# A third product divided once more in a Winograd-form matmul chain, with the product order and buffers that it needs

**Trace summary.** One profiled execution on the slowest core, in us unless ns is written; L12 is line 12 of the kernel. 1 busy time (PEld: TensorE's weight loads), 2 busy tenths in 40 slices (PEclk: granted clock), 3 DMA queues, 4 the chain that ended last, 5 costly groups with the idle time before them and its releaser, 6 DMA issues.

```text
span 3591.1 us, 48720 instructions; the slowest of 8 cores (3542.6 to 3591.1 us)
## 1 busy us (share of the span) xinstructions
PE 3496.9 (97%) x18880; PEld 1849.2 (51%) x18880; DVE 2097.0 (58%) x2268; ACT 299.8 (8%) x359; POOL 196.6 (5%) x371
## 2 busy tenths in 40 slices
PE   5999999999999999999999999999999999989998
PEld 3445555555555555555555555555444444434443
DVE  5466766666666676666555576666433333336665
ACT  4100000000000000000000000000000000001111
POOL 1000000000000000000000000000000011110000
PEclk8889999999999999999999999999999999999999
DMA  8556777777777777676566555657576789999997
GB/s 236 101 114 140 148 151 147 156 156 150 145 149 149 150 148 146 148 151 136 105 110 115 109 107 111 132 118 187 123 164 155 190 132 166 155 204 227 247 237 214
DMA packets 133266, 550.47 MB, mean 153 GB/s; under 512 B 16944, under 2 KB 44464, under 8 KB 102960
## 3 DMA queue, kind: packets, MB, share of 16 engines
q0 software_dynamic: 47808, 320.89, 52.1%
q1 hardware_dynamic: 83072, 198.28, 18.2%
q10 hardware_dynamic: 2160, 28.18, 2.5%
HBM read 764.42 MB, written 86.97 MB: 237 GB/s over the span
## 4 chain that ended last, share of the span: by engine, by line
PE 92%; DMA 6%; DVE 1%; issue 1%; ACT 0%; POOL 0%; DVEq 0%; SPq 0%; POOLq 0%; ACTq 0%
PE pr L529 66%; PE prc L561 16%; PE prc L529 9%; DMA wh<-wd 3%; DMA xs<-x 1%; DMA wb<-wm 0%; DMA mkb<-mask 0%; DVE bns L829 0%; ACT xn L698 0%; PE prc L523 0%; ACT xop L708 0%; ACT d L726 0%; DVE wh L884 0%; DVE d L1107 0%; DVE d L1100 0%
## 5 line engine op out<-in xcount | busy, mean ns | idle before, releaser
L529 PE MATMUL pr<-xop,wh 128*128 128x512 f16 x6848 | 1523.9, 382 | 1.4 <-ACT xop L708 1.4
L529 PEld LDWEIGHTS pr<-xop,wh 128*128 128x128 f16 x6848 | 674.1, 98 | 787.7 <-issue 55.5
L529 PE MATMUL pr<-hop,wh 128*128 128x512 bf16 x3440 | 757.6, 381 | 29.9 <-DMA wh<-wd 28.8
L884 DVE TENSOR_TENSOR wh<-wh,wh 128x4096 f16<-128x4096 f16 (+2 forms) x264 | 581.4, 2203 | 64.7 <-DMA wh<-wd 51.5
L529 PEld LDWEIGHTS pr<-hop,wh 128*128 128x128 f16 x3440 | 337.3, 98 | 442.4 <-issue 42.2
L529 PE MATMUL prc<-hop,wh 128*128 128x512 bf16 x1376 | 304.8, 379 | 0.0
L529 PE MATMUL pr<-xop,wb 128*128 128x512 f16 x1280 | 281.9, 379 | 0.1
L561 PE MATMUL prc<-xop,wh 128*128 128x256 f16 x1968 | 242.7, 273 | 0.2 <-DVE u L975 0.2
L529 PEld LDWEIGHTS prc<-hop,wh 128*128 128x128 f16 x1376 | 134.7, 98 | 162.3
L561 PEld LDWEIGHTS prc<-xop,wh 128*128 128x128 f16 x1968 | 190.7, 98 | 43.2 <-issue 1.0
L1055 DVE TENSOR_REDUCE red<-mkb 128x32 f32<-128x1024 int32 x128 | 152.7, 1214 | 91.4 <-DMA mkb<-mask 91.4
(11 more groups left out here) (112 smaller groups left out, 2212.0 us busy)
## 6 DMA issues: line engine op xcount, KB each, us to landing
wh<-wgu POOLq DMA_DIRECT2D x172, 1024.0 KB, 10.0
mkb<-mask SPq DMA_DIRECT2D x128, 512.0 KB, 7.0
wh<-wd POOLq DMA_DIRECT2D x64, 896.0 KB, 9.8
wb<-wm POOLq DMA_DIRECT2D x32, 1024.0 KB, 10.2
wh<-wd POOLq DMA_DIRECT2D x32, 960.0 KB, 12.9
hT<-hx SPq DMA_DIRECT2D x43, 640.0 KB, 7.5
hop<-hT ACTq DMA_DIRECT2D x10, 1792.0 KB, 18.0
xs<-x SPq DMA_DIRECT2D x16, 1024.0 KB, 30.5
```

What stands on the lines that cost most here:

```text
L529: ins = te.matmul(ps[:, m * 512:(m + 1) * 512], w[:, (m * kt + k) * 128:(m * kt + k + 1) * 128], x[:, k * 512:(k + 1) * 512], start=(first ...
L884: ve.tensor_tensor(dst[:, 0:kt * 256], a[:, 0:kt * 256], b[:, 0:kt * 256], op).then_inc(s, 1)
```

**Old kernel.**

| what | value |
|---|---|
| time, median of 3 runs | 3599.99 us (3597.2 lowest) |
| profiled execution | 3592.71 us |
| its span, slowest core (all cores) | 3591.1 us (3542.6 to 3591.1) |
| TensorE busy | 3496.9 us, 97% |
| VectorE busy | 2097.0 us, 58% |
| ScalarE / GpSimd busy | 299.8 us / 196.6 us |
| DMA | 550.47 MB, mean 153 GB/s |
| chain that ended last | PE 92%, DMA 6%, DVE 1%, issue 1% |

**Reference program.**

```python
xn = layernorm(x)                                   # x: 4 x 2048 x 4096, float32
block = mask.reshape(128, 32, 128, 32).sum((1, 3)) > 0
s = einsum('bsk,nk->bsn', xn, weight * repeat(block))       # 4096 x 4096
g = einsum('th,ih->ti', xn, w_gate) * s_gate        # w_gate, w_up: 11008 x 4096, int32
u = einsum('th,ih->ti', xn, w_up) * s_up
f = einsum('ti,hi->th', silu(g) * u, w_down) * s_down       # 4096 x 11008
out = x + s * silu(f)
```

**Modification.** P6 = S2 T2 is divided as well in groups 2 to 50, and the order is P1 P6 P2 P7 P5 P3 P4, so that an undivided product follows each divided one (P4's last piece now lies between the halves of the next group's P1). The T2 quarters take 12 KB a partition. For this the separate silu and c22 buffers go (silu of gate is written to u2 and to pB, half of c22 into PSUM), the h store is cut in two, and the mask comes in 256 pieces of 128 x 512, seven a group in groups 2 to 38. The T1 operand of the first down pass, which lies over the T2 quarters, is loaded in the last masked group instead of four groups earlier. S3 of a gate/up group is made at the end of the group before; in a masked group it stays at the group's start. The order of the output blocks and of the partial sums follows the new order of the products.

```diff
 PROD = (("A11", "B11"), ("S2", "T2"), ("A12", "B21"), ("S3", "T3"),
-        ("S1", "T1"), ("A22", "T4"), ("S4", "B22"))
-P1, P6, P2, P7, P5, P4, P3 = range(7)
+        ("S1", "T1"), ("S4", "B22"), ("A22", "T4"))
+P1, P6, P2, P7, P5, P3, P4 = range(7)
+DEEP = (P6, P7, P4)
+OUTS = (0, 1, 3, 2)
...
-    return 2 * (n - 2) + (1 if q == P4 else 0)
+    return 3 * (n - 2) + DEEP.index(q)
...
+                    if deep(m):
+                        gp.wait_ge(pq, 4 * dno(m, P6) + 4)
                     w_load(n, "A21")
...
-                    product(pA, wslot(n, "A11"), operand("B11"), kt, True)
...
+                    half(pA, w, x, kt, True, 0)
+                    if deep(n - 1):
+                        quarter_end(n - 1, P4)
+                    half(pA, w, x, kt, True, 1).then_inc(pt, 1)
+
+                    if deep(n):
+                        quarters(n, P6)
+                    else:
...
+                        product(pB, wslot(n, "S2"), operand("T2"), kt, True)
...
-                    product(pA, wslot(n, "A12"), operand("B21"), kt, False)
...
+                    half(pA, w, x, kt, False, 0)
+                    if deep(n):
+                        quarter_end(n, P6)
+                    half(pA, w, x, kt, False, 1).then_inc(pt, 1)
...
                     if kd == "gu":
+                        sc.wait_ge(v_12, n)
+                        silu_cols(u2, u2, sgc, 2 * n, a_12)
                         sc.wait_ge(pt, pt_at(n, P2))
-                        sc.wait_ge(v_hb, n)
-                        silu_cols(sl, pA, sgc, 2 * n, a_11)
+                        silu_cols(pB, pA, sgc, 2 * n, a_11)
...
+                    if n == N_DN0 - 1:
+                        x_loads(n, P6, "T1")
...
+                    if deep(n - 1):
+                        o21 = so[2] if pk == "mk" else u3
+                        e3(n - 1, P4, u3)
...
+                        e4(n - 1, P4, o21)
+                        s2(n)
+                        if deep(n):
+                            q1(n, P6)
+                        e5(n - 1, P4, o21, v_21)
+                        if deep(n):
+                            q2(n, P6)
...
+                    if n >= 2 and pk == "gu":
+                        h_a(n - 1, 0)
+                        h_a(n - 1, 1)
+                        if n == 2:
+                            token_quarters("T4", P4, 8)
+                        h_diff(n - 1)
                     if kd == "mk":
                         mask_mul(n, "A12", v_m12)
...
+                    if kd == "mk" or n == N_DN0:
+                        s3(n)
...
                     if deep(n):
+                        q3(n, P6)
                         mask_reds(n, 0)
+                        e1(n, P6, u2)
+                        e2(n, P6, u2)
+                        q4(n, P6)
+                        e3(n, P6, u2)
+                        e4(n, P6, u2)
                         mask_reds(n, 1)
+                        s4(n)
                         q1(n, P7)
-                        q23(n, P7)
...
+                        e5(n, P6, u2, v_u2)
+                        q2(n, P7)
+                        q3(n, P7)
                         mask_reds(n, 2)
```

More of the change, by code:

```diff
@@ L179, in build_nc @@
         u3 = f4("u3", 4096)
[L180 to L186, removed]
+        c22b = at("c22b", AC + 8192, 512, F32)
+        hy = c22b[:, :].bitcast(BF16)
+        hx = at("hx", AC + 10240, 1536, BF16)
+        mkb = [at(f"mkb{i}", AC + 13312 + 2048 * i, 512, I32) for i in range(2)]
+        me = [at(f"me{i}", AC + 13312 + 2048 * i, 512, I32) for i in range(2)]
+        so = [at(f"so{i}", AC + o, 1024, BF16) for i, o in enumerate((8192, 13312, 8192, 10240))]
         qah, qbh = at("qah", AC + 29696, 1024, F16), at("qbh", AC + 31744, 1024, F16)
         qab, qbb = at("qab", AC + 29696, 1024, BF16), at("qbb", AC + 31744, 1024, BF16)
-        tq = {r: [at(f"tq{r}{i}", AC + 33792 + 12288 * k + 4096 * i, 2048, F16) for i in range(3)]
-              for k, r in enumerate(("T3", "T4"))}
+        tq = {r: [at(f"tq{r}{i}", AC + o + 4096 * i, 2048, F16) for i in range(3)]
+              for r, o in (("T2", 17408), ("T3", 33792), ("T4", 46080))}
         sgc = at("sgcol", AC + 58368, 2 * NGU, F32)
@@ L213, in build_nc @@
         du3 = f4("du3", 8192)
[L214 to L219, removed]
+        d11 = f4("d11", 29696)
+        d22 = f4("d22", 33792)
+        d21 = f4("d21", 37888)
+        prb = [f4(f"prb{i}", 15360 + 4096 * i) for i in range(3)]
+        xrb = [f4(f"xrb{i}", 41984 + 4096 * i) for i in range(2)]
+        srb = [at("srb0", AC + 27648, 1024, BF16), at("srb1", AC + 50176, 1024, BF16)]
         top.enter_context(nc.sbuf_tensor("arena", [128, (base - nc.sbuf_base) + AC + 61024], mybir.dt.uint8))
@@ L315, in _ @@
                     h_store(n - 1)
[L316 to L322, removed]
+                    if 2 <= n <= 38:
+                        for i in range(7 * (n - 2) + 2, min(7 * (n - 2) + 9, 256)):
+                            mask_piece(i)
+                    if n == 40:
                         sy.wait_ge(v_bm, 1)
@@ L349, in _ @@
                 for n in range(N_MK0, N_DN0):
-                    if n == N_MK0:
-                        me_load(2)
-                    elif N_MK0 + 2 <= n < N_DN0 - 1:
+                    if N_MK0 < n < N_DN0 - 1:
                         me_load(n - N_MK0 + 1)
-                    for i in range(4):
+                    for i in OUTS:
                         s_store(n, i)
@@ L358, in o_store @@
                     p, g = dpass(n), dgrp(n)
-                    if n == NG - 1 and i == 3:
-                        src = du2[n % 2]
-                        for m, s in ((0, o_lh), (1, o_sem(n, 3)[0])):
+                    if n == NG - 1 and i == 2:
+                        src = d21
+                        for m, s in ((0, o_lh), (1, o_sem(n, 2)[0])):
                             sy.wait_ge(v_lf, m + 1)
-                            sy.dma_start(d_out[g, 3][:, m * 512:(m + 1) * 512],
+                            sy.dma_start(d_out[g, 2][:, m * 512:(m + 1) * 512],
                                          src[:, m * 512:(m + 1) * 512]).then_inc(s, 16)
@@ L399, in _ @@
                 for n in range(N_DN0, NG):
-                    for i in range(4):
+                    for j, i in enumerate(OUTS):
                         o_store(n, i)
-                        q = 4 * (n - N_DN0) + i
+                        q = 4 * (n - N_DN0) + j
                         if q == 61:
@@ L569, in quarters @@
                     d = dno(n, q)
-                    w = wslot(n, "S3" if q == P7 else "A22")
-                    r = "T3" if q == P7 else "T4"
+                    w = wslot(n, PROD[q][0])
+                    r = PROD[q][1]
                     x, tt1, tt2, tt4 = xop[XSLOT[r]], *tq[r]
                     a11, a12, a21, a22 = (w[:, i * 1024:(i + 1) * 1024] for i in range(4))
+                    if q == P6:
+                        a21 = wslot(n, "A11")[:, 0:1024]
                     if n == 2:
-                        te.wait_ge(v_tq, 4 if q == P7 else 8)
-                    if q == P7:
+                        te.wait_ge(v_tq, 4 * DEEP.index(q) + 4)
+                    if q == P6:
+                        te.wait_ge(v_s2, n)
+                    elif q == P7:
                         te.wait_ge(v_s3, n)
@@ L633, in _ @@
                         te.wait_ge(a_11, n)
-                    product(pA, wslot(n, "A11"), operand("B11"), kt, True)
[L636 to L639, removed]
-                    else:
-                        te.wait_ge(v_12, n - 1)
-                    product(pB, wslot(n, "S2"), operand("T2"), kt, True)
+                    w, x = wslot(n, "A11"), operand("B11")
+                    half(pA, w, x, kt, True, 0)
[4 more added lines that the diff above has]
+                        quarters(n, P6)
+                    else:
+                        te.wait_ge(v_s2, n)
+                        if n == 1:
+                            te.wait_ge(v_t, 3)
+                            te.wait_ge(v_ha, 1)
+                        else:
+                            te.wait_ge(v_12, n - 1)
+                        product(pB, wslot(n, "S2"), operand("T2"), kt, True)
                     if kd == "mk":
@@ L648, in _ @@
                     te.wait_ge(a_p1, n)
-                    product(pA, wslot(n, "A12"), operand("B21"), kt, False)
+                    w, x = wslot(n, "A12"), operand("B21")
+                    half(pA, w, x, kt, False, 0)
+                    if deep(n):
+                        quarter_end(n, P6)
+                    half(pA, w, x, kt, False, 1).then_inc(pt, 1)
                     if deep(n):
@@ L662, in _ @@
                     te.wait_ge(v_s1, n)
-                    te.wait_ge(v_u2, n)
+                    if deep(n):
+                        te.wait_ge(v_12, n - 1)
+                        te.wait_ge(v_ha, min(n, NGU))
+                    else:
+                        te.wait_ge(v_u2, n)
```

(131 more changed lines are left out.)

313 lines of the change are left out of this document (144 added, 169 removed).

**Predicted.** TensorE was taken to bound the kernel where the change acts. 3600 - 39 + 6 + 14 + 5 = 3586 us, lowered to 3580 us for slack counted twice; range 3556 to 3606 us.

**Outcome.** Run time went up by 1.9%.

The change makes the kernel slower: 3660.5, 3663.4 and 3680.3 us against 3597.2 and 3600.0 us before, a ratio of 1.019 (95% interval 1.012 to 1.026). The profiled execution took 3680.25 us; its slowest core, shown here, has a span of 3678.7 us, the eight cores lie between 3585.9 and 3678.7 us (before: 3542.6 to 3591.1).

What follows compares the result with a forecast made beforehand.

Steps and rivals of the forecast that it cites:

- The step that failed: Gate/up groups: VectorE's chain of about 6.7 us against TensorE's 6.9 us of other work; waits 6 us in all.
- The saving: Gate/up stage: dividing S2 T2 takes 0.79 us out of each of 49 groups (2 to 50), 39 us.
- The masked groups: Eight masked groups: VectorE's chain 8.4 us, wait 1.5 us, a few tenths at A22 T4; 14 us in all.
- The turn to the down stage: Turn to down stage: T1 operand (1.8 MB) no longer loaded ahead, beside weight loads already waited for; 5 us more.
- The down passes: Down groups: they keep their products, and gain or lose little.
- The route to the other side: Every gate/up group waits 0.7 us at two handovers (R's additions, pA), taking back 57 us, ending near 3618 us.

**Why the prediction was wrong.**

The forecast was 3580 us (3556 to 3606), from 39 us saved and 25 us given back. Measured were 3660.5 to 3680.3 us, 1.9% slower than before.

**The main cause** is the new handling of the mask, and not the work that the third divided product adds. Space for the T2 quarters was taken from the two mask buffers, so the mask comes in 256 pieces of 256 KB instead of 128 of 512 KB, seven a group. Two buffers and seven pieces in 46 us leave a load at most 2/7 x 46 = 13.1 us on average, and as placed as little as about 7 us. A piece landed after 7.1 us in the median and up to 15.9. VectorE, which takes its work in program order here, stood 142 us for mask pieces on the slowest core with the additions that TensorE needs behind them. TensorE waited 62.9 us in groups 2 to 38 (mean of the cores) against 2.0 before, and these groups took 56.4 us more than before, where about 23 less were forecast (a saving of 36 x 0.79 = 28 us, less 36 x 0.15 = 5 us of waits). With the mask loads alone left out, the kernel took 3560.8 to 3591.3 us, level with the one before (ratio 0.9997), and the same 36 groups took 1669.1 instead of 1744.6 us. With all loads kept and two of the seven reductions moved, it took 3600 and 3612 us, and VectorE did not wait for the mask at all. So the loads and the places of the reductions are shown as the cause; how the loss divides between the smaller pieces as such and the slack that the third divided product used up is not.

**The step that failed**: the forecast put down "one mask piece" among VectorE's work of a handover (from the divided A22 T4 to the next divided S2 T2) as its reduction alone, and otherwise left the mask as it was. It never asked when the piece's load could be issued and how long it takes. It took 6.7 us of VectorE's chain against 6.9 us of TensorE's other work and forecast 0.1 to 0.2 us of waiting a group. For the chain without load waits that is right: in the run without mask loads most groups took 45.97 us, 13 of them, in which a row of mask blocks is closed by a transpose at the first, sixth or seventh reduction, 46.4 to 47.1, and the 36 of them 46.2 on average once the 6.5 us of the start-up at group 2 are taken off, 0.2 us above a group free of waits. With the mask loads a group took 2.5 us more than one free of waits (48.46 - 45.97), 1.7 of it waits of TensorE. The warning stood in the profile before: the mask reduction had 91.4 us of idle time ahead of it, all for its DMA, at twice the piece and four instead of seven a group (VectorE by form, 200 to 2200 us):

```profile
L1055 DVE TENSOR_REDUCE red<-mkb 128x32 f32<-128x1024 int32 x127 | 151.5, 1214 | 91.4 <-DMA mkb<-mask 91.4
```

I left that row unread because TensorE did not wait there. All of these waits stood at one reduction of the four, for which a load had 4.0 us; in the changed kernel they stood at three of seven, though none of these had less than 6.7 us. So the shortest time alone does not tell what TensorE loses.

**A size that I would have had wrong had I asked**: half a piece does not land in half the time. The median from issue to landing was 7.0 us with 512 KB and 7.1 with 256 KB in the changed kernel, 2.7 at the least; with the reductions moved the same 256 KB took 5.3. I read this as a piece waiting for the transfers beside it, the 1 MB weight loads above all, more than for its own. This agrees with the Trainium skill, "DMA: Bandwidth & Descriptors", section "Issuing engines are not separate DMA queues": transfers started by different engines run on the same 16 DMA engines and interleave. Here the piece issued 0.5 us behind the weight load, from another engine's queue, took 13.48 us.

**The saving** was right: a divided product costs 6.1 instead of 6.9 us. A group without waits took 45.97 us in the run without mask loads, against 46.76 before.

**The masked groups** came out close to the forecast of 14 us of waits. A wait of 1.5 us at the first addition of S2 T2 was expected in each, from 8.4 us of VectorE's chain; measured were 3.6 us in the first of the eight groups and 1.2 to 1.6 in the others, 12.8 in all, and 2.0 us in eight waits at the second additions. The kernel before had 4.2 us of other waits there (mean of the cores), behind a late block of the masked weight, which are gone.

**The turn to the down stage**: 5 us more were expected, as T1 is loaded later. Measured were 1.9 us more: TensorE waited 5.8 us at the turn (mean of the cores, 2.2 to 9.8), against 3.9 before. On the slowest core it stood 7.2 us for the first addition of the last A22 T4, with VectorE 5.0 us for a weight block and then 3.3 us for the down operand ahead of it; before it stood 4.5 us for a weight block. Of the 28.8 us of waits for weights that the forecast pointed to, only these 4.5 were at this turn. Down pass 1 itself took 340.2 us against 343.1. Together groups 42 to 51 rose by 7.3 us: TensorE's waits rose from 8.0 to 20.6 us, less 9 x 0.79 = 7.1 us saved, which leaves about 2 us without a name.

**The down passes** were expected to stay as they are. Pass 3 rose by 10.4 us. The new product order puts the closing operations of C12, which wait for a load of x, ahead of the next group's S2. With these operations moved behind S2, the pass took 324.0 us; with them in their place it took 332.7, and 328.3 and 330.3 in the two runs that changed only the mask. The forecast had followed the products' order there, and not what VectorE does between two of them.

**The route to the other side** was named with the wrong cause. 3618 us by 0.7 us at each of two handovers in every group needed VectorE's or ScalarE's own work to be late; that cost under 5 us of waits (250 to 2060 us) when no mask load was late.

**The clock** took a part that the forecast had at zero. In groups 2 to 38 the cores spent 29 us on average at 1.2 GHz (6.8 to 51.2 us), mostly right behind waits of TensorE of 1.9 to 4.7 us; half of it, 14.5 us, is lost time by my estimate. Before, seven of the eight cores had none there. It is within the 56.4 us and the spread of the cores, and goes with its cause: without mask loads it was 3.4 us on seven cores and 6.8 on one. Cores 0 and 1 also ran 50 to 61 us at a granted clock of 0.81 near the start of this stretch, but in the kernel before as well as after, so that is no part of the difference.

What stays open: of the 35 us that the moved reductions did not give back, 26 are waits of TensorE, most of them behind late weight blocks; why the weights are late there and were not in the kernel before is not shown. The kernel with a third mask buffer, or with pieces of the old size beside the third divided product, was not tried, since no space for it is left beside the T2 quarters.

**What to carry to other kernels.**

When buffers shrink to make room, work out for each load the time from the release of its buffer to the use of its data, and set it against the landings in the profile, the slow ones too, and not against the bytes: with two buffers and k pieces a period, no order gives all loads more than 2/k of the period. Here a shortest time of 6.7 us went with 142 us of waits of VectorE, and one of 9.0 us with none, though single pieces took up to 11.6 us there. Look also at what stands ahead of the load in its queue: a load behind a store that waited for VectorE was issued 4 to 5 us after its buffer was free. A late load of a side task held everything behind it in VectorE's program order, so waits that TensorE does not feel yet are rows to read before the slack behind them is spent. The Trainium skill, "Perfetto Trace Analysis", section "Optimization Strategy", takes the same gap, repeated through a stretch on the engine that should be saturated, as a possible sign that there is no room for the next tile. Here the repeated gap was plainest on VectorE, which was 63% busy: 60 waits for mask pieces, and moving two reductions removed them all with the same two buffers.

**What the runs showed of the hardware that I had not expected.**

- Landing time hardly depended on size here: 7.0 us for 512 KB, 7.1 us for 256 KB, with 1 MB weight loads beside both. It depended more on when the load was issued: with two reductions moved the same 256 KB took 5.3 us (medians).
- Weight loads can be late enough to be felt although the DMA engines are busy only 71% of the stretch: with two reductions moved VectorE waited 50.9 us for weight blocks, without the mask's 64 MB 6.2 us. The same bytes did not do it by themselves: 3.9 us in the changed kernel and none in the kernel before, which had the DMA engines 70% busy.
- A wait of 3.44 us of TensorE was followed by a stretch at half the clock that cost about as much as half the wait: the 32 matmuls behind it took 8.75 us instead of 7.07.
- The changed kernel's cores lay 64 us apart in groups 2 to 38 (1709.3 to 1773.1) while VectorE waited for mask pieces, 7 us with two reductions moved, and 2 us without mask loads.
